# A graph kernel on 8 cores: first list behind mask 14, last list in a sum bank, and matmuls of zeros

**Profile.** How to read it: one execution, slowest core, us unless ns; L and a number is a source line. 1 busy time by engine, 2 the same in 40 slices (tenths; PEclk the granted TensorE clock), 3 DMA queues, 4 the chain that set the end, 5 groups by cost and what they waited for, 6 DMA issues and landing times.

```text
span 227.8 us, 6552 instructions; the slowest of 8 cores (220.2 to 227.8 us)
## 1 busy us (share of the span) xinstructions
PE 190.3 (84%) x2540; PEld 163.3 (72%) x2540; DVE 180.8 (79%) x525; ACT 147.0 (65%) x302; POOL 116.1 (51%) x119
## 2 busy tenths in 40 slices
PE   0976994665998889995899999997979959999960
PEld 0312684554887779995699999997969959999640
DVE  3449790999359889999999999998869986779740
ACT  2378692295894008972587988886868847899210
POOL 8108560087881245488667866578545680222200
PEclk9999999566569999999999999999999988999976
DMA  6999999976999806998899999999999999410010
GB/s 143 284 324 329 324 346 213 403 246 190 290 292 334 328 12 190 320 351 338 218 357 299 323 332 326 323 339 326 315 322 321 341 323 319 166 43 4 0 40 25
DMA packets 8055, 58.78 MB, mean 258 GB/s; under 512 B 1387, under 2 KB 1644, under 8 KB 3485
## 3 DMA queue, kind: packets, MB, share of 16 engines
q0 software_dynamic: 5520, 40.96, 53.9%
q1 hardware_dynamic: 2482, 17.18, 23.9%
q10 hardware_dynamic: 18, 0.18, 0.4%
HBM read 62.01 MB, written 0.33 MB: 274 GB/s over the span
## 4 chain that ended last, share of the span: by engine, by line
PE 50%; DVE 22%; DMA 15%; issue 7%; SPq 2%; ACT 0%; ACTq 0%; DVEq 0%
PE psum L546 25%; DMA ring<-at_own 15%; PE psum L527 12%; DVE junk L969 5%; DVE masked_own L822 5%; PE psum L555 4%; PE psum L430 3%; DVE row_hot L880 2%; PE psum L419 2%; SPq L369 1%; PE psum L407 1%; PE psum L615 1%; DVE stats L805 1%; DVE listed L907 1%; DVE column_hot L872 1%
## 5 line engine op out<-in xcount | busy, mean ns | idle before, releaser
L713 ACT ACTIVATE masked<-psum 125x500 fp8e4<-125x500 f32 x150 | 83.6, 595 | 21.4 <-PE psum L527 17.0
L546 PE MATMUL psum<-first,masked 125*128 125x129 f16 (+1 forms) x1200 | 93.5, 221 | 0.0
L969 DVE SCALAR_TENSOR_TENSOR junk<-raw 125x1250 fp8e4<-125x1250 f32 x60 | 89.2, 1515 | 3.0 <-DMA raw<-adj_rows,half_index 2.9
L546 PEld LDWEIGHTS psum<-first,masked 125*128 125x128 fp8e4 x1200 | 75.0, 98 | 0.5 <-ACT masked L713 0.4
L527 PE MATMUL psum<-moving,raw 128*128 128x125 bf16 x600 | 58.2, 220 | 8.7 <-issue 5.6
L1202 POOL DMA_INDIRECT raw<-adj_rows,half_index x30 | 42.9, 1430 | 21.0 <-PE psum L527 10.6
L527 PEld LDWEIGHTS psum<-moving,raw 128*128 128x128 bf16 x600 | 42.4, 102 | 11.4 <-issue 6.4
L430 PE MATMUL psum<-first,masked_own 125*128 125x128 f16 (+1 forms) x400 | 35.0, 249 | 1.4 <-DVE masked_own L822 0.8
L430 PEld LDWEIGHTS psum<-first,masked_own 125*128 125x128 fp8e4 x400 | 30.3, 114 | 6.7 <-issue 3.9
L419 PE MATMUL psum<-raw 96*128 96x512 bf16 (+1 forms) x80 | 23.5, 393 | 11.9 <-DVE masked_own L822 11.7
L822 DVE SCALAR_TENSOR_TENSOR masked_own<-ring,psum 125x625 fp8e4<-125x625 f32 x25 | 19.5, 805 | 10.6 <-DMA ring<-at_own 5.8
(11 more groups left out here) (146 smaller groups left out, 203.2 us busy)
## 6 DMA issues: line engine op xcount, KB each, us to landing
ring<-at_own SPq DMA_DIRECT2D x5, 1562.5 KB, 22.8
raw<-at_own SPq DMA_DIRECT2D x2, 1562.5 KB, 27.4
x_all<-x_nodes SPq DMA_DIRECT2D x4, 640.0 KB, 19.3
at_keep<-at_own SPq DMA_DIRECT2D x1, 1562.5 KB, 13.0
raw<-y_t SPq DMA_DIRECT2D x1, 625.0 KB, 6.0
raw<-adj_rows,half_index POOLq DMA_INDIRECT x30, 15.6
x<-h_own SPq DMA_DIRECT2D x1, 320.0 KB, 41.6
ring<-y_nodes SPq DMA_DIRECT2D x1, 320.0 KB, 4.6
```

What stands on the lines that cost most here:

```text
L546: last = nc.tensor.matmul(sums_of(g)[:, 0:width], masked[0:ROWS, n % MASKED, b * G:b * G + P], first[0:ROWS, j, cols], start=j == 0 and wi ...
L713: nc.scalar.activation(masked[0:ROWS, n % MASKED, 0:GROUP], bank_of("group", n)[0:ROWS, 0:GROUP], ACT.Relu, saturate=False).then_inc(maske ...
L969: nc.vector.scalar_tensor_tensor(out=junk[0:G, k % 2 * PART:(k % 2 + 1) * PART], in0=entries, scalar=1.0, in1=entries, op0=ALU.is_equal, o ...
```

**Old kernel.**

| | us |
|---|---|
| time, median of 3 runs | 230.69 (229.65 to 231.2) |
| profiled execution, its own time | 229.59 |
| span of its slowest core (core 4) | 227.8 |
| spans of the other cores | 220.2 to 227.5 |
| TensorE matmul busy | 190.3 (84%) |
| VectorE busy | 180.8 (79%) |
| ScalarE busy | 147.0 (65%) |
| GpSimd busy | 116.1 (51%) |
| bytes by DMA | 58.78 MB |

**Reference program.**

```python
h = max(layernorm(x), 0)
A = adj * (y @ y.T)                     # y: one-hot labels, 16 classes
A = A / max(sum(abs(A), axis=1), 1e-12)
x = x + 0.9 * (A @ h) + 0.1 * h0
h = max(layernorm(x), 0)
support = adj @ h
x = x + relu(concat([h, support]) @ weight + bias)
```

**Modification.** On VectorE, `hot_part(0)`, `hot_rows(0)`, the inversion of piece 2 and `finish_list(0)` now stand right behind mask 14 instead of behind masks 16 and 18. On TensorE the first list is gathered between own sums 9 and 10, and fewer own sums stand ahead of masks 16 and 17. The tables of the last list are built in groups 2 and 3 from copies of the positions in SBUF, its matmuls write into the sum bank of group 5, and it is finished in group 6. Before the turns 17, 22, 34 and 36 of the own loop TensorE does 8, 8, 4 and 6 matmuls of 512 columns with zero operands that add zeros to the own sums.

```diff
+    LAST_LIST_IN = 5
-    SUMS_FIRST = {7: 1, ..., 14: 4, 15: 5, 16: 8, 17: 13, 18: 14}
+    SUMS_FIRST = {7: 1, ..., 14: 4, 15: 5, 16: 6, 17: 12, 18: 14}
+    LIST_AT = 10
+    FILL = {17: 8, 22: 8, 34: 4, 36: 6}
...
+        pos = sb("pos", [P, REST])
+        last_list_ps = bank(4 + LAST_LIST_IN % 2)[:, BANK // 2:BANK // 2 + 3 * LISTED]
...
+                def fill(count):
+                    for k in range(count):
+                        nc.tensor.matmul(bank(4 + k % 2).rearrange("p (a n) -> p a n", n=ZEROS), ones16[:, :],
+                                         code_weights[:, 0:ZEROS].unsqueeze(1).to_broadcast([P, BANK // ZEROS, ZEROS]),
+                                         start=False, stop=False)
...
                 for t in range(2, TILES + 1):
+                    fill(FILL.get(t, 0))
                     until = TILES if t == TILES else 0 if t < min(SUMS_FIRST) else SUMS_FIRST.get(t, t - (2 if t >= CATCH_UP else 4))
                     while sums < until:
+                        if sums == LIST_AT:
+                            list_part(0)
                         sum_own(sums)
                         sums += 1
...
-                    if t == PARTS[0][1] + 3:
-                        list_part(0)
...
+                        if g == LAST_LIST_IN:
+                            list_part(len(PARTS) - 1)
...
-                    if g == 2 and q == 1:
-                        list_part(2)
                     if g == 2 and q == 8:
                         pe.wait_ge(own_split, 1)
-                        pe.wait_ge(list_copied, len(PARTS))
+                        pe.wait_ge(hot_read, 1)
...
+                def keep_places(k):
+                    lo, hi, _ = PARTS[k]
+                    cols = slice(lo - OWN_TILES, hi - OWN_TILES)
+                    v.wait_ge(needed, k + 1)
+                    v.wait_ge(numbered, k + 1)
+                    v.wait_ge(placed, k + 1)
+                    for i, numbers in enumerate((tile_no, row_no, number_ps)):
+                        nc.vector.tensor_tensor(value[0:ROWS, i, cols], numbers[0:ROWS, cols], need[0:ROWS, cols], ALU.mult)
+                    nc.vector.tensor_copy(pos[0:ROWS, 0:cols.stop], pos_ps[0:ROWS, 0:cols.stop]).then_inc(hot_read, 1)
...
                     if t == PARTS[0][1] - 1:
                         need_part(0)
                         measure(2)
-                    if t == PARTS[0][1] + 1:
                         hot_part(0)
                         hot_rows(0)
                         invert_piece(2)
-                    if t == PARTS[0][1] + 3:
                         finish_list(0)
...
                 check(0, 2)
-                hot_part(2)
+                keep_places(2)
                 check(0, 3)
-                check_places(2)
                 for g in range(1, LISTED - 2):
                     check(g, 0)
                     start_tile(g - 1)
                     norm_tile(g - 1)
+                    if g == LAST_LIST_IN + 1:
+                        finish_list(2)
                     if g > 1:
                         invert_tile(g - 2)
                     check(g, 1)
                     add_tile(g - 1)
                     measure_tile(g - 1)
-                    if g == 1:
-                        hot_rows(2)
-                    if g == 2:
-                        finish_list(2)
                     check(g, 2)
+                    if g == LAST_LIST_IN - 3:
+                        hot_part(2)
+                        check_places(2)
                     check(g, 3)
+                    if g == LAST_LIST_IN - 2:
+                        hot_rows(2)
```

More of the change, by code:

```diff
@@ L77, in listed_path @@
     X_AFTER = (0, 1, 3, 3)
-    SUMS_FIRST = {7: 1, 8: 1, 9: 2, 10: 2, 11: 3, 12: 3, 13: 4, 14: 4, 15: 5, 16: 8, 17: 13, 18: 14}
+    SUMS_FIRST = {7: 1, 8: 1, 9: 2, 10: 2, 11: 3, 12: 3, 13: 4, 14: 4, 15: 5, 16: 6, 17: 12, 18: 14}
+    LIST_AT = 10
+    FILL = {17: 8, 22: 8, 34: 4, 36: 6}
     CATCH_UP = 35
@@ L254, in listed_path @@
         hot_ready = sem("hot_ready")
+        hot_read = sem("hot_read")
         gathered_list = sem("gathered_list")
@@ L454, in list_part @@
                 def list_part(k):
+                    to = last_list_ps if k == len(PARTS) - 1 else list_ps
                     lo, hi, n = PARTS[k]
@@ L459, in list_part @@
                     for t in range(LISTED_FROM[k] - OWN_TILES, hi - OWN_TILES):
-                        last = nc.tensor.matmul(list_ps[0:G, at:at + 3 * n], row_hot[0:ROWS, t, :],
+                        last = nc.tensor.matmul(to[0:G, at:at + 3 * n], row_hot[0:ROWS, t, :],
                                                 column_hot[0:ROWS, t, :, 0:n],
@@ L845, in hot_part @@
                     group = a if k == 0 else b
[L846 to L851, removed]
+                    if k == len(PARTS) - 1:
+                        v.wait_ge(hot_read, 1)
+                        pos_of = pos
+                    else:
+                        pos_of = pos_ps
+                        v.wait_ge(needed, k + 1)
+                        v.wait_ge(numbered, k + 1)
+                        v.wait_ge(placed, k + 1)
+                        for i, numbers in enumerate((tile_no, row_no, number_ps)):
+                            nc.vector.tensor_tensor(value[0:ROWS, i, cols], numbers[0:ROWS, cols], need[0:ROWS, cols], ALU.mult)
+                    link(nc.vector.tensor_scalar(a0, pos_of[0:ROWS, from_cols], -(base + (each - 1) / 2), 1.0 / each, ALU.add, ALU.mult))
                     link(nc.vector.tensor_scalar(a, a0, ROUND, ROUND, ALU.add, ALU.subtract))
-                    link(nc.vector.scalar_tensor_tensor(out=b, in0=a, scalar=-float(each), in1=pos_ps[0:ROWS, from_cols],
+                    link(nc.vector.scalar_tensor_tensor(out=b, in0=a, scalar=-float(each), in1=pos_of[0:ROWS, from_cols],
                                                         op0=ALU.mult, op1=ALU.add))
@@ L858, in hot_part @@
                         nc.vector.scalar_tensor_tensor(out=numbers_of,
-                                                       in0=pos_ps[0:ROWS, from_cols].unsqueeze(1).to_broadcast([ROWS, 3, width]),
+                                                       in0=pos_of[0:ROWS, from_cols].unsqueeze(1).to_broadcast([ROWS, 3, width]),
                                                        scalar=FIRST_PLACE[k + 1] - 0.5, in1=value[0:ROWS, :, from_cols],
@@ L863, in hot_part @@
                         early = slice(0, from_cols.start)
-                        nc.vector.scalar_tensor_tensor(out=place[0:ROWS, 0, early], in0=pos_ps[0:ROWS, early], scalar=base - 0.5,
+                        nc.vector.scalar_tensor_tensor(out=place[0:ROWS, 0, early], in0=pos_of[0:ROWS, early], scalar=base - 0.5,
                                                        in1=need[0:ROWS, early], op0=ALU.is_gt, op1=ALU.mult,
@@ L902, in finish_list @@
                     nc.vector.tensor_copy(entries_of[0:G, 3 * at:3 * (at + n)],
-                                          list_ps[0:G, 3 * at:3 * (at + n)]).then_inc(list_copied, 1)
+                                          (last_list_ps if k == len(PARTS) - 1 else list_ps)[0:G, 3 * at:3 * (at + n)]
+                                          ).then_inc(list_copied, 1)
                     v.wait_ge(list_copied, k + 1)
@@ L1065, in _ @@
                     measure_tile(g - 1)
-                    if g == 1:
+                    check(g, 2)
+                    if g == LAST_LIST_IN - 3:
+                        hot_part(2)
+                        check_places(2)
+                    check(g, 3)
+                    if g == LAST_LIST_IN - 2:
                         hot_rows(2)
-                    if g == 2:
-                        finish_list(2)
-                    check(g, 2)
-                    check(g, 3)
                     if g == LABEL_CHECK_AT:
```

**After the run.** Change in run time: -4.5%.

| | before | changed |
|---|---|---|
| time, median of 4 runs each (us) | 230.47 (229.65 to 231.2) | 220.13 (218.46 to 220.49) |
| ratio, 95% interval | | 0.9548 (0.9481 to 0.9616) |
| profiled execution, its own time | 229.59 | 220.39 |
| span of its slowest core | 227.8 (core 4) | 218.7 (core 1) |
| start of the last own mask, median of 8 cores | 81.5 | 72.1 |

What follows compares the result with a forecast made beforehand. The end of VectorE's own masks, held back in turns with TensorE, was taken to set the kernel's end. Gap 4.5, zeros 3 and last list 0.5 us sum to 8 us: 230.7 to 222.7 us, 8 in 10 between 217.5 and 228.5.

Steps and rivals of the forecast that it cites:

- the first list's work in VectorE's gap: VectorE before mask 15: list work begins in the 5.30 us idle gap; 4.5 us counted as gained for mask 19.
- The zeros: TensorE, tiles 22 to 29: zeros hold the clock or restore it sooner; at most 6 us, 3 us counted.
- The forecast's mechanism: TensorE at half clock from 40 to 66 us delays VectorE's masks; at full clock tiles cost 0.86 instead of 1.6 us.
- The last list's move: Tables and copy leave the saturated VectorE stretch behind the masks: perhaps 1.5 us, but they return in groups 2 to 6; 0.5 us counted.
- The end of the masks sets the end of the kernel: Transfers pause until the own masks end and free the third buffer, then are 99% busy.
- The last chunk's landing as a new limit: After the zeros' gain the last chunk's landing becomes the limit, one reason to count 3 of 6 us.
- The other side: Clock falls anyway, 26 zeros cost 11 us, late list work holds buffers: about 234 us; chance 0.06 for slower by over 1%.

**Why the prediction was right, and which term was too small.**

The forecast was 222.7 us (217.5 to 228.5), faster, against 220.1 us measured: right in direction and inside the range, by a gain of 10.3 us where 8 were counted. The closeness is in part luck: the forecast took the list work at its old length, and with the arithmetic held near that length the whole change gained only 4.5 us. The rest came from a shortening that the forecast did not have. Point by point:

- **The main cause: the first list's work in VectorE's gap.** With the first list moved alone, no zeros and the last list where it was, the kernel took 222.8 instead of 229.8 us: 7.0 us. Taking the 26 matmuls of zeros out of the changed kernel left 222.4 us, a gain of 7.4 us without them.
- **The size of that term was wrong.** The forecast counted 4.5 us, from the 5.30 us that VectorE stood idle before mask 15, and took the list work at the 8.2 us it had cost. Mask 19 came 7.6 us earlier (50.5 to 42.9 us, medians of 8 cores; 6.3 us earlier without the zeros). What it left out is that the work itself got shorter: the arithmetic of list 0 shrank from 5.26 to 1.25 us, because it no longer ran beside GpSimd's multiplications. Forcing the overlap back in the changed kernel, by inverting piece 2 before the row table, brought the arithmetic to 4.43 us on all cores and the time to 225.4 us (ratio to the kernel before 0.9809, against 0.9548 for the changed kernel; the intervals do not overlap). Mask 19 was then only 2.6 us earlier than before, not 4.5, with TensorE's clock down to 0.66 in 40:50 on seven cores. So the move pays in full only together with the shortening. A row of the profile before could have told it: four instructions on 125x4 elements took 1.1 to 1.3 us each, their neighbours 0.17 us.
- **A shorter arithmetic alone gives nothing.** In the kernel before, with the inversion placed behind the arithmetic, it took 1.58 us and mask 19 started 5.5 us earlier, but the time stayed (229.6 us): ScalarE began its share later, and VectorE waited 4.3 us for it further on. In the change the gap takes in the list work and the inversion together, and ScalarE starts earlier, too: in the changed kernel's slowest core ScalarE's rectification starts at 37.5 us, in that of the kernel before at 44.2 us. What the earlier inversion is worth by itself no run separates.
- **The zeros: counted at 3 us; measured between 0.4 and 2.3 us, by what stands beside them.** Alone on the kernel before they brought 2.1 us (229.8 to 227.7 us; 1.5 to 3.4 by the interval), in the changed kernel 2.3 us (222.4 to 220.1 us, timed apart), and beside the first list's move without the last list's 0.4 us (222.8 to 222.3 us); in the last two pairs the intervals overlap. The forecast's mechanism, that TensorE at its upper clock shortens the masks behind mask 19, holds, but the zeros are not its main source: from mask 19 to mask 39 the kernel before needed 31.9 us, the changed kernel without zeros 29.6 us and with them 28.8 us (medians of 8 cores). With them the clock was 1.00 from 40 to 70 us on seven of eight cores. They held it where TensorE waited 0.98 us for mask 15 (seven of eight cores of the changed kernel), not over a long wait: with the longer arithmetic forced back TensorE waited 4.2 us, and the clock was 0.66 in 40:50 on seven cores although all 26 were there.
- **The last list's move: counted at 0.5 us.** Without the zeros, the kernels with and without it took 222.4 and 222.8 us. With the zeros 220.1 and 222.3 us, timed apart and with overlapping intervals. 0.5 us fits the first pair; the second leaves up to 2 us open.
- **The end of the masks sets the end of the kernel: held.** From the last mask to the end it was 143.0 us before and 142.5 us after (medians of 8 cores), and in five of six experiments the time moved within 1.4 us of the last mask. In the sixth (first list moved and zeros in, last list as before) it moved by 2.3 us less, as one core had a stretch of 149.2 us behind its masks; why it had is open.
- **The last chunk's landing as a new limit did not come.** VectorE waited 0.18 us for it on the slowest core, as its load was issued at about 44 instead of 51.6 us.
- **The other side** (the clock falls anyway, the zeros cost double, 234 us) was seen on one core in part: on core 3 of the changed kernel the clock fell to 0.63 in 32:34, the first eight zeros took 3.21 instead of 1.89 us, and the masks ended at 78.0 us, still 4.5 us earlier than on the same core before.

**What to carry to other kernels.**

An idle gap ahead of a late transfer can be worth more than its length (here 6.3 us at mask 19 without the zeros, for a gap of 5.3) if the work moved into it also leaves a crowded place: look at the lengths of the moved instructions, not only at their sum, and ask what ran beside them. When a short instruction is six times as long as its neighbours of the same size, look for the instruction of another engine that ends with it, and try an order that lets the other start later. But follow what that other engine feeds, or the gain comes back as a wait. The matmuls of zeros held the clock here over waits of TensorE of up to 1.0 us, and not over waits of 4.2 to 4.7 us; try the kernel without them before crediting them with the gain.

**What the runs showed of the hardware.**

- VectorE's small instructions on SBUF operands were held up beside GpSimd's tensor-tensor instructions: 0.16 or 0.17 us alone, 0.65 to 1.28 us when they met one of 1.13 or 1.28 us. Each held-up instruction ended 0.02 to 0.03 us after the GpSimd instruction that it had met, so a chain of dependent small ones that took 1.25 us alone took 5.26 us. VectorE's masks, with one operand in PSUM, took 0.80 us all the same, beside GpSimd or not. The Trainium skill says this in "SBUF — State Buffer", section "Who interferes with whom": a VectorE instruction with two SBUF inputs, or one in a 2-port mode, shares its second port pair with GpSimd, and the later one is blocked for the whole instruction. The traces agree with it: the slowed ones are `TENSOR_TENSOR` and `SCALAR_TENSOR_TENSOR` with both inputs in SBUF, and `TENSOR_SCALAR` and `CAST` from SBUF (that these ran in a 2-port mode no trace shows).
- Matmuls of 512 columns of zeros with weights of ones, which leave the sums unchanged, kept TensorE's clock up in the changed kernel: 1.00 in 40:50 on seven of eight cores with them, 0.61 to 0.84 on seven of eight when they were taken out. The Trainium skill, "TensorE: Matmul & The Clock Gate", section "What's actually happening", has the reduced rate as the default that activity releases; the traces agree, and show that the activity may be idle work.
- The clock can differ between the cores of one execution: in the changed kernel core 3 fell from 1.00 in 30:32 to 0.52 in 34:36, the lower level of 1.2 GHz for most of that stretch, while the other seven stayed at 1.00, and it finished its masks 5.1 to 7.6 us later than they did. The kernel with the first list and the zeros only showed the same on its core 3 (0.55 in 32:34).
